# Line sums by TensorE, and a new order around three stages of a four-layer image kernel on eight cores

**Profiler page.** How to read it: one execution, slowest core, us unless ns; L and a number is a source line. 1 busy time by engine, 2 the same in 40 slices (tenths; PEclk the granted TensorE clock), 3 DMA queues, 4 the chain that set the end, 5 groups by cost and what they waited for, 6 DMA issues and landing times.

```text
span 224.6 us, 7414 instructions; the slowest of 8 cores (219.0 to 224.6 us)
## 1 busy us (share of the span) xinstructions
PE 195.6 (87%) x3082; PEld 120.4 (54%) x3082; DVE 151.1 (67%) x274; ACT 109.4 (49%) x152; POOL 24.9 (11%) x24
## 2 busy tenths in 40 slices
PE   5798799998959799789899996989889999998891
PEld 5564455564535488525544342464435999973330
DVE  2239888998899363667207798987667448887633
ACT  2134678886964780797434753000436312124462
POOL 0000123315000000000000002000037000001042
PEclk9999999999996999999969999999999999999997
DMA  5997345299100000000000999920000000000013
GB/s 74 321 295 269 121 168 188 70 261 340 66 0 4 3 0 0 1 3 3 3 6 0 306 290 318 363 128 3 0 0 3 3 7 3 6 3 0 1 50 140
DMA packets 3632, 21.45 MB, mean 96 GB/s; under 512 B 528, under 2 KB 784, under 8 KB 2064
## 3 DMA queue, kind: packets, MB, share of 16 engines
q1 hardware_dynamic: 3600, 20.98, 29.1%
HBM read 19.93 MB, written 1.05 MB: 93 GB/s over the span
## 4 chain that ended last, share of the span: by engine, by line
PE 58%; DVE 13%; ACT 11%; issue 11%; DMA 4%; POOL 1%; DVEq 0%; ACTq 0%; SPq 0%; POOLq 0%
PE ps L1008 58%; DMA WORK<-xall 4%; ACT WORK L465 3%; ACT WORK L370 2%; DVE WORK L614 1%; DVE st L736 1%; POOL gm L334 1%; ACT R L396 1%; DVE WORK L762 1%; DVE PAIRS L596 1%; DVE CSUM L646 1%; ACT JUNK L409 1%; DVE XBS L830 1%; ACT R L564 1%; DVE WORK L785 1%
## 5 line engine op out<-in xcount | busy, mean ns | idle before, releaser
L1008 PE MATMUL ps<-WORK,WT 64*64 64x512 f32 (+1 forms) x256 | 44.6, 623 | 4.3 <-ACT WORK L465 2.1
L465 ACT ACTIVATE WORK<-ps,BC 128x1024 f32<-128x1024 f32 x24 | 26.1, 1113 | 20.3 <-PE ps L1008 20.2
L1008 PE MATMUL ps<-BANDS 64*64 64x128 f32 x960 | 27.5, 270 | 0.3 <-issue 0.2
L1008 PEld LDWEIGHTS ps<-BANDS 64*64 64x64 f32 x960 | 26.7, 132 | 1.6 <-issue 1.5
L1008 PEld LDWEIGHTS ps<-WORK,WT 64*64 64x64 f32 (+1 forms) x256 | 13.1, 141 | 24.7 <-issue 24.4
L614 DVE TENSOR_TENSOR WORK<-WORK,R 128x2048 f32<-128x2048 f32 x8 | 18.3, 2288 | 1.9 <-ACT R L386 1.9
L1008 PE MATMUL ps<-WORK,P 64*64 64x256 f32 x256 | 17.4, 407 | 1.9 <-ACT R L396 1.0
L646 DVE TENSOR_REDUCE CSUM<-WORK 128x32 f32<-128x2048 f32 x8 | 18.2, 2276 | 0.0
L1008 PE MATMUL ps<-WORK,SHARE 128*32 128x256 f32 x256 | 15.9, 382 | 1.7 <-DMA WORK<-xall 1.3
L396 ACT ACTIVATE R<-ps 128x2048 f32<-128x2048 f32 x7 | 13.2, 1879 | 6.2 <-PE ps L1008 5.9
L1008 PE MATMUL ps<-WT,KC 128*128 128x256 f32 x56 | 14.3, 390 | 0.5 <-DVE LS L930 0.5
(11 more groups left out here) (155 smaller groups left out, 286.6 us busy)
## 6 DMA issues: line engine op xcount, KB each, us to landing
WORK<-xall SPq DMA_DIRECT2D x7, 1024.0 KB, 6.9
BANDS<-band SPq DMA_DIRECT2D x1, 3584.0 KB, 26.6
BANDS<-band SPq DMA_DIRECT2D x1, 2560.0 KB, 17.5
BANDS<-band SPq DMA_DIRECT2D x1, 1536.0 KB, 9.7
WT<-wmats SPq DMA_DIRECT2D x1, 1344.0 KB, 12.8
WORK<-xall SPq DMA_DIRECT2D x2, 512.0 KB, 7.5
XOWN<-xown SPq DMA_DIRECT2D x1, 1024.0 KB, 11.7
out<-WORK SPq DMA_DIRECT2D x4, 256.0 KB, 2.2
```

What stands on the lines that cost most here:

```text
L465: nc.scalar.activation(dst, unit(unit_of(job, s)), ACT.Silu, bias=BC[:, bias:bias + 1]).then_inc(out_of(job, s)[0], 1)
L1008: return nc.tensor.matmul(o, lhsT, rhs, start=start, stop=stop)
```

**Timings so far.**

| what | value |
|---|---|
| median of 3 runs | 226.4 us (223.94 to 226.46) |
| profiled execution, its own time | 226.66 us |
| span of its slowest core (6) | 224.6 us |
| spans of the 8 cores | 219.0 to 224.6 us |
| granted TensorE clock, mean by core | 0.979 to 0.996 |
| busy: TensorE / VectorE / ScalarE / GpSimd | 195.6 / 151.1 / 109.4 / 24.9 us |

**Computes.**

```python
x = x + _L0_conv_ref(_gn(x), ...)   # relu(P1 . x + 0.1 * P3 . mean(x)), then batch norm over all images
x = x + _L1_conv_ref(_gn(x), ...)   # dense silu blocks, a product of two embeddings, residual blocks
x = x + _L2_conv_ref(_gn(x), ...)
x = x + _L3_conv_ref(_gn(x), ...)   # three depthwise convolutions with gates, modulator, layer norm, projection

# layer 0, its end
x = jax.nn.relu(A1 + 0.1 * A3[..., None])
mean = x.mean(axis=(0, 2, 3), keepdims=True)
var = x.var(axis=(0, 2, 3), keepdims=True)
xn = (x - mean) * jax.lax.rsqrt(var + BN_EPS)

# layer 2: a convolution of three taps along h, and sums along both axes of the image
y = lax.conv_general_dilated(xc, W, window_strides=(1, 1), padding=[(1, 1), (0, 0)], ...) + b
agent_sum = jnp.sum(y, axis=3, keepdims=True)
time_sum = jnp.sum(y, axis=2, keepdims=True)
g = (agent_sum + time_sum - y) / scale
out = jax.nn.relu(g + res)
```

**Change tried.** Six things are changed.

1. First layer: the constant rows (`constants`) are written for chunks 0 and 2 only, once for each of the two banks; `row_factors` now writes only the rows of its four images and starts its sums anew. Chunk 6 takes `layer0` ahead of `row_factors`, as the earlier chunks do.
2. Batch norm: VectorE takes relu and sum of its half of the last chunk in one instruction, then squares that half itself, where ScalarE squared both halves. The copy of WPC comes after the sums, and TensorE's products of XOWN change their order to match.
3. To channels: the first pair's shift products stand in the middle of its turned products.
4. Third layer: the first pair's line sums are taken by TensorE (`line_products`, identity products that add up four interleaved partial sums in PSUM) and gathered by VectorE in one reduction (`gather_sums`), in the place of two reductions over the whole pair. `line_sums` is split in two, and VectorE's order is new.
5. TensorE's order there (JOBS) is new: `rw` and `rh` are the line products, `t` stands ahead of `yl` for the first pair, `l3` is cut into `l3c` and `l3g`, with `l3c` ahead of `yt` for the second pair; the unused products of `b2` and of `c2` are gone.
6. Last stage: `modulator(2)` stands between `variance(0)` and `variance(1)`.

```diff
--- before.py
+++ after.py
@@ -79,11 +79,12 @@
         ("s1", 1, 2), ("ein2", 0, None), ("s2", 0, 0), ("ein3", 0, None), ("ein", 1, 1), ("m0a", 0, 0), ("ein1", 1, None),
         ("s2", 1, 2), ("m0b", 0, 3), ("ein2", 1, None), ("m1p", 0, None), ("m1a", 0, 0), ("ein3", 1, None), ("m1b", 0, 3),
         ("m0a", 1, 2), ("op", 0, None), ("m0b", 1, 1), ("oa", 0, 0), ("m1p", 1, None), ("m1a", 1, 2), ("ob", 0, 3),
-        ("m1b", 1, 1), ("op", 1, None), ("b2", 0, None), ("oa", 1, 2), ("c2", 0, 3), ("ob", 1, 1), ("yu", 0, 0), ("yl", 0, None),
-        ("c2", 1, 2), ("t", 0, 3), ("yt", 0, None), ("yu", 1, 1), ("yl", 1, None), ("c3", 0, 3), ("t", 1, 2),
-        ("yt", 1, None), ("l3", 0, None), ("c3", 1, 3), ("l3q", 0, None))
-
-BUSY = {(0, 0): (1, 3), (1, 0): (0, 3), (1, 1): (2, 3)}
+        ("m1b", 1, 1), ("op", 1, None), ("rw", 0, None), ("oa", 1, 2), ("c2", 0, 3), ("rh", 0, None), ("ob", 1, 1),
+        ("yu", 0, 0), ("t", 0, 3), ("yl1", 0, None), ("c2", 1, 2), ("yl2", 0, None), ("yt", 0, None), ("yu", 1, 1),
+        ("yl1", 1, None), ("c3", 0, 3), ("yl2", 1, None), ("t", 1, 2), ("l3c", 0, None), ("yt", 1, None),
+        ("l3g", 0, None), ("c3", 1, 3), ("l3q", 0, None))
+
+BUSY = {(0, 0): (1, 3)}
 
 WARM = 17
 UNIT = {(job, s): u for job, s, u in JOBS}
@@ -402,12 +403,11 @@
                 nc.scalar.activation(R[:, 0:1024], unit(2), ACT.Relu,
                                      accum_out=xs[:, 0, NCH - 1:NCH]).then_inc(sem("relu_done"), 1)
 
-            def last_squares(u):
-                act.wait_ge(*((sem("last_relu"), 1) if u else (sem("relu_done"), NCH)))
-                act.wait_ge(sem("relu_sq"), NCH - 1 + u)
-                n = NCH - 1 + u
-                nc.scalar.activation(JUNK[:, 0:1024], R[:, 1024 * u:1024 * (u + 1)], ACT.Square,
-                                     accum_out=xs[:, 1, n:n + 1]).then_inc(sem("relu_sq"), 1)
+            def last_squares():
+                act.wait_ge(sem("relu_done"), NCH)
+                act.wait_ge(sem("relu_sq"), NCH - 1)
+                nc.scalar.activation(JUNK[:, 0:1024], R[:, 0:1024], ACT.Square,
+                                     accum_out=xs[:, 1, NCH - 1:NCH]).then_inc(sem("relu_sq"), 1)
 
             def copy_rows(ch):
                 act.wait_ge(sem("ct_mm"), ch + 1)
@@ -455,8 +455,7 @@
                 relu_squares(ch)
             copy_rows(NCH - 1)
             last_relu()
-            last_squares(0)
-            last_squares(1)
+            last_squares()
 
             nc.scalar.preload_act_table_set("silu_and_others")
 
@@ -706,20 +705,20 @@
             TS(CBR[:, :], ident, BC[:, CB:CB + 1], 0.5 * (H + W - 1) / scale, ALU.mult, ALU.mult).then_inc(sem("taps_set"), 1)
             link(TS(WPC[:, :], WT[:, WPI, :], BC[:, LG:LG + 1], None, ALU.mult))
             TT(CEN[:, :], ident, meanm, ALU.subtract).then_inc(sem("cen_set"), 1)
+
+
+            half = R[:, 1024:2048]
+            dve.wait_ge(sem("relu_mm"), NCH)
+            dve.wait_ge(sem("relu_sq"), NCH - 1)
+            TS(half, unit(3), 0.0, 0.0, ALU.max, ALU.add, accum_out=xs[:, 0, NCH:NCH + 1]).then_inc(sem("last_relu"), 1)
+            dve.wait_ge(sem("last_relu"), 1)
+            link(STT(out=SQ[:, 0, 0:1024], in0=half, scalar=1.0, in1=half, op0=ALU.mult, op1=ALU.mult,
+                     accum_out=xs[:, 1, NCH:NCH + 1]))
+            dve.wait_ge(sem("relu_sq"), NCH)
+            nc.vector.tensor_reduce(small[:, 0:2], xs[:, :, :], AX.X, ALU.add).then_inc(sem("bnsum_ready"), 1)
             dve.wait_ge(sem("wpc_mm"), 1)
             cp(WPC[:, :], ps[:, 0, 0:P])
             TT(PB2[:, :], ps[:, 1, 0:1], BC[:, PB:PB + 1], ALU.add).then_inc(sem("wpc_ready"), 1)
-
-
-
-            half = R[:, 1024:2048]
-            dve.wait_ge(sem("relu_mm"), NCH)
-            dve.wait_ge(sem("relu_sq"), NCH - 1)
-            TS(half, unit(3), 0.0, None, ALU.max).then_inc(sem("last_relu"), 1)
-            dve.wait_ge(sem("last_relu"), 1)
-            link(nc.vector.tensor_reduce(xs[:, 0, NCH:NCH + 1], half, AX.X, ALU.add))
-            dve.wait_ge(sem("relu_sq"), NCH + 1)
-            nc.vector.tensor_reduce(small[:, 0:2], xs[:, :, :], AX.X, ALU.add).then_inc(sem("bnsum_ready"), 1)
             dve.wait_ge(sem("bn_mm"), 1)
             link(TS(small[:, 8:10], ps[:, 4, 0:2], 1.0 / (B * W * C), None, ALU.mult))
             link(STT(out=small[:, 3:4], in0=small[:, 8:9], scalar=small[:, 8:9], in1=small[:, 9:10], op0=ALU.mult,
@@ -807,16 +806,24 @@
             def raw_sums(s, middle):
 
                 v = XBS[:, s, :].rearrange("p (h w) -> p w h" if middle else "p (h w) -> p h w", h=H)
-                if s == 0:
-                    dve.wait_ge(sem("sums_zero"), 1)
                 nc.vector.tensor_reduce(sums[:, s, 1, W * middle:W * (middle + 1)], v, AX.X, ALU.add
                                         ).then_inc(sem("raw_sums"), 1)
 
+            def gather_sums():
+
+                dve.wait_ge(sem("sums_zero"), 1)
+                dve.wait_ge(sem("line_mm"), 2)
+                nc.vector.tensor_reduce(sums[:, 0, 1, :], ps[:, 7, 0:8 * W].rearrange("p (n t) -> p n t", t=4), AX.X, ALU.add
+                                        ).then_inc(sem("raw_sums"), 1)
+
+            def line_means(s):
+                v, f = sums[:, s, :, :], gm[:, NS + s, :]
+                dve.wait_ge(sem("raw_sums"), 3 if s else 1)
+                link(TS(v[:, 1, :], v[:, 1, :], 1.0 / W, f[:, 0:1], ALU.mult, ALU.subtract))
+
             def line_sums(s):
 
                 g, v, f = rows(G(s)), sums[:, s, :, :], gm[:, NS + s, :]
-                dve.wait_ge(sem("raw_sums"), 2 * (s + 1))
-                link(TS(v[:, 1, :], v[:, 1, :], 1.0 / W, f[:, 0:1], ALU.mult, ALU.subtract))
                 link(TS(v[:, 1, :], v[:, 1, :], f[:, 3:4], float(W), ALU.mult, ALU.mult))
                 dve.wait_ge(sem("normed1"), s + 1)
                 TT(v[:, 0, H:H + W], v[:, 1, H:H + W], g[:, H - 1, :], ALU.subtract)
@@ -869,23 +876,24 @@
             add_x2(0)
             second_scaled(1)
             stats_x2(0)
-            raw_sums(0, 0)
+            add_second(1)
             factors(1, 0)
-            add_second(1)
+            gather_sums()
+            line_means(0)
             norm(1, 0, G(0))
-            raw_sums(0, 1)
+            line_sums(0)
             add_x2(1)
             stats_x2(1)
-            line_sums(0)
+            raw_sums(1, 0)
             factors(1, 1)
-            raw_sums(1, 0)
+            raw_sums(1, 1)
             norm(1, 1, G(1))
-            raw_sums(1, 1)
-            line_sums(1)
             for j in range(2):
                 add_x3(0, j)
                 stats_x3(0, j)
             stats(2, 0)
+            line_means(1)
+            line_sums(1)
             factors(2, 0)
             norm(2, 0, G4(0))
             for j in range(2):
@@ -1061,8 +1069,8 @@
                 if ch == 0:
                     pe.wait_ge(sem("ctc_ready"), 1)
                     pe.wait_ge(sem("p3_loaded"), 16)
-                for a in range(W4):
-                    mm(ps[quarter[a], bank, 256:512], PLUS[quarter[a], :], CTC[quarter[a], :], True, False)
+                for a in range(W4 if ch in (0, 2) else 0):
+                    mm(ps[quarter[a], bank, 256:512], PLUS[quarter[a], :], CTC[quarter[a], :])
 
             def row_factors(ch):
                 bank = rows_bank(ch)
@@ -1071,8 +1079,9 @@
                     for r in range(2):
                         for q in range(2):
                             k, at = 4 * q + n, 256 + 2 * H * n
-                            last = mm(ps[quarter[2 * r + q], bank, at:at + 2 * H], SUMA[pair[r], ch % 2, 32 * k:32 * (k + 1)],
-                                      P3[pair[r], k, :], False, n == W4 - 1)
+                            out = slice(H * (2 * r + q), H * (2 * r + q) + XCH)
+                            last = mm(ps[out, bank, at:at + 2 * H], SUMA[pair[r], ch % 2, 32 * k:32 * k + XCH], P3[pair[r], k, :],
+                                      True, True)
                 last.then_inc(sem("ct_mm"), 1)
 
             def add_rows(ch):
@@ -1123,7 +1132,7 @@
             sums0(4, 1)
             for ch in range(2, NCH):
                 constants(ch)
-                if ch < NCH - 2:
+                if ch < NCH - 1:
                     layer0(ch)
                     row_factors(ch)
                 else:
@@ -1154,13 +1163,13 @@
 
             keep_clock(3, 3)
             pe.wait_ge(sem("xown_loaded"), 16)
+            for k in range(WB):
+                turned(OV, k, 1, ident, k % 4 == 0, False)
+            pe.wait_ge(sem("bnsum_ready"), 1)
+            mm(ps[:, 4, 0:2], rowm, small[:, 0:2]).then_inc(sem("bn_mm"), 1)
             pe.wait_ge(sem("wpc_ready"), 1)
             for k in range(WB):
                 turned(OV, k, 0, ident, k % 4 == 0, False)
-            pe.wait_ge(sem("bnsum_ready"), 1)
-            mm(ps[:, 4, 0:2], rowm, small[:, 0:2]).then_inc(sem("bn_mm"), 1)
-            for k in range(WB):
```

(49 more changed lines are left out.)

**Predicted.** TensorE, ScalarE and VectorE share the chain at the first layer's end and batch norm; from second block to bands VectorE leads into TensorE. 0.6 + 0.95 + 0.2 + 0.25 = 2.0 us, from 226.4 to 224.3 us, range 221.5 to 226.8.

**Outcome.** Run time went up by 2.1%.

The changed kernel took 229.98 us (229.23 to 231.0, 4 runs) against 225.59 us before (223.94 to 226.46, 4 runs): a ratio of 1.0214 (95% interval 1.017 to 1.0258). It is slower, clear of the noise, by 2.1%; whether by more than 2% is open, as the interval reaches from 1.7 to 2.6%. 224.3 us had been forecast, and the time lies above the range of 221.5 to 226.8 us. Ratios are taken over the fast runs alone (in a slow run the cores of one die ran longer at a lower clock), so they are not exactly the quotients of the medians, which would be 1.0195 here.

The account below looks back on a forecast made before the run.

Parts of the forecast that it names:

- Line products: Third layer: sixteen identity products of 128 columns enter TensorE, about 2 us for eight; the first pair's norm comes barely earlier.
- the way to a slower kernel: Strided line products well over 2 us per eight, gather and last output product delayed, clock falling in the taps: 228.5 us.
- Context products ahead of the spread products: Third layer: two context products of 0.86 us stand before the second pair's spread products; 0.2 us gain left for the layer.
- The two reductions taken from VectorE: Third layer: reductions of 1.21 and 1.93 us leave VectorE; the second pair's additions gain about 1 us.
- First layer: Leaving out constant rows counts nothing; chunk 6's products, started about 1.2 us earlier, gain 0.6 us if the clock holds.
- Batch norm: VectorE's relu starts with ScalarE's, then VectorE squares its half; sum of sums near 81.55 instead of 82.50: 0.95 us.
- Last stage: A modulator product fills the variance's wait of 0.26 us: 0.25 us gain.
- The four terms: Gains for first layer 0.6, batch norm 0.95, line sums 0.2 and last stage 0.25 us, summed to 2.0 us.

**Why the prediction was wrong.**

**The main cause.** The kernel became slower by 2.1% because of the third layer's new form. With the third layer alone put back to its old form the kernel took 226.75 us against 225.59 before (ratio 1.0042, 1.0001 to 1.0083); with everything new it took 229.98 us (ratio 1.0214). In the traces the third layer grew by 2.44 us, mean of eight cores, and the stretch behind it, up to the first gelu of the bands (ScalarE's first instruction on the fourth layer's convolutions), by 1.06 us. Two things in it made most of that, each shown by mending it alone: line products that read in steps of 128 bytes, and two context products ahead of the spread products.

**Line products, the step that failed first.** The prediction gave eight identity products of 128 columns about 2 us, from eight others of that size in the trace before, and so had the first pair's norm come barely earlier. The first eight took 2.02 us, but the second eight, which read tokens 32 places (128 bytes) apart one after the other, took 3.75 us at the full granted clock, VectorE waited 2.41 us for them (core 2), and the norm came 9.76 us behind the add of x2 (the second block's result) instead of 7.79 us. With the second eight made to read 128 neighbouring tokens, and the gather to pick the sums apart, they took 2.03 us in the same place under the same loads of the bands, the norm came at 8.11 us, and the kernel took 227.08 us. The other 0.32 us are not theirs: the norm came at 8.11 us too with the third layer put back to its old form, behind a pause of VectorE that no run explains. The price of a matrix product was taken from its size, and its read form was left out of the sum, though the prediction named it as the way to a slower kernel, to 228.5 us. Of that way the strided products, the late gather and the late last output product (it started at 141.17 us on core 2, behind them) came true. The fall of the clock in the third layer's taps, which it also wanted, did not: the granted clock was 1.00 from 130 to 158 us on all eight cores, and it fell only behind the layer. The Trainium skill, page "SBUF — State Buffer", in its section on the DMA port swizzle, says that reads run at full rate when successive ones fall in the same line of 16 bytes, that a read which crosses to another line pays, and that for fp32 this lets four values go free. By that rule the first eight, in groups of four neighbouring float32, should run freely and the second eight, with every read in another line, should not, and the trace agrees: 2.02 and 3.75 us. All of them write their sums to PSUM in plain order, so the write has no part in the difference.

**Context products ahead of the spread products, the second step that failed.** The spread products bring the second pair's line terms into its output; the context products are the first of the fourth layer for the first pair. The prediction saw that two context products (0.86 us each) would stand ahead of the spread products, and a reduction ahead of the second pair's norm, against about 1 us of gain on VectorE, and wrote 0.2 us of gain for the layer all the same: no sum gives that term. The two context products took 1.95 us, and they wait for the first pair's norm (they started at 160.38 us on core 2), while what the spread products need was there by about 160.5 us. So the add of the second pair's output came 4.08 us behind that norm instead of 1.67. (The norm itself had moved up: it came 7.31 us behind the second pair's instead of 9.79, so the add came as late behind the latter as before, 11.39 us for 11.46, and nothing was gained by the earlier norm.) Worse, the work that could have filled TensorE's wait for the second pair's statistics was used up: it waited 1.91 us instead of 0.17, the granted clock fell to 0.50, and the sixteen context and gate instructions that follow took 8.80 us instead of 7.34. With only these two jobs exchanged the kernel took 226.32 us (ratio 1.0025, 0.999 to 1.006), the add came at 2.58 us, and the first gelu of the bands 9.28 us behind the last norm on all eight cores, against 10.34 on average. In the four kernels with the context products ahead (the changed one and three others) this last stretch was longer on seven, six, four and seven of eight cores; in the three changed ones with the spread products first, on none.

**The two reductions taken from VectorE.** They did leave it (151.1 to 148.4 us busy), and the second pair's add of x2 came 1.0 us sooner behind the norm, as forecast. That norm itself was 1.97 us later, so nothing was left. The second pair's norm behind its second reduction was seen in the prediction; putting the norm first brought that norm 0.9 us forward and the first pair's next norm 1.45 us back from it.

**First layer.** The prediction counted nothing for leaving out the constant rows, since they mostly lie under the relu, and 0.6 us for the new order of chunk 6 if the clock holds. The term put at nothing was the wrong one, twice over. The rows' own time did count: relu 0 to relu 5 took 34.22 us instead of 35.20, and 35.04 us came back when they were written again. And without them the clock did not hold. Chunk 7's products, which wait for the column sums, ran at the lowered clock on seven of eight cores, six of them behind a wait of TensorE of over 2 us (one had 1.23 us, with chunk 6 slow already), and relu 6 to relu 7 took 7.98 us instead of 6.20. In sum the first layer was 0.59 us longer where 0.6 had been expected as gain. That it is longer at all is not shown: from relu 0 to relu 7 the changed kernel took 49.62 us and the three others with the same first layer 48.83, 49.08 and 49.96 us, on either side of the 49.04 before, one profiled execution each. What is shown is that the gain did not come.

What the two edits do to the clock is plainer in a count: of the sixteen sets of products (chunks 6 and 7 on eight cores), how many ran slow. Before, chunk 6 was slow on five cores and chunk 7 on one; the prediction read the slowest core alone, where chunk 6 took 3.27 us. With the changed first layer it was ten in the changed kernel, and eight, eight and ten in the three others. With the rows written again in every chunk and the new order kept, it was two, both in chunk 7 (6.37 us), and relu 0 to relu 7 took 48.17 us: where the clock held, the order gave 0.87 us for the 0.6 forecast. With the old order and the rows left out, chunk 7 was at full clock on all eight, but chunk 6 slow on seven (8.35 us against 7.63). So the rows that looked unneeded had shortened TensorE's waits: with the new order, from 2.3 to 1.7 us ahead of chunk 6.

For a single core it cannot be told ahead: with the third layer put back, whose first layer is the changed kernel's own, one core ran chunk 7's products in 1.96 us behind a wait of 2.65 us, where a core of the changed kernel took 3.69 us behind 2.18 us. The Trainium skill, page "TensorE: Matmul & The Clock Gate", part 1, describes the gate as one of two rates, set by how busy the array has lately been. The trace agrees: the granted clock was 0.50 while core 2 ran chunk 7's products and the rows behind them (73.8 to 78.4 us) and 1.00 in the third layer, and 3.69 us against 1.96 is near the factor of two.

**Batch norm: right.** The prediction let VectorE start its relu with ScalarE's and square its own half, and forecast 0.95 us up to the sum of sums, and 0.96 was measured (3.75 to 2.79 us behind relu 7, on every core); 0.19 us of it went again, since the matrix product of the sums now starts only as the XOWN products ahead of it in TensorE's order end (83.71 us on core 2, for sums begun at 83.13). Through to the first norm 0.82 us were gained.

**Last stage: right in kind.** The prediction put a modulator product into a wait of 0.26 us and took 0.25 us. The product fills the wait, but the stage became only 0.13 us shorter. (The four terms sum to 2.0 us, which from 226.4 gives 224.4; the 224.3 of the forecast is a slip that changes nothing.)

**Whether that is all.** With chunk 6's old order, the flat second line products, the spread products first and the norm first, and all else of the change kept, the kernel took 223.68 us against 225.50 before (ratio 0.9926, 0.9898 to 0.9954). So the causes add up, and the kept parts are a gain of 0.7% where 0.9% had been forecast for the whole. No run joined these mends with the rows written again, which had given the shortest first layer. The norm first was no part of the gain. Two things stay open. The bands took 27.4 to 27.6 us on every core before, and 27.4 to 29.6 us after and in the other kernels, with pauses of 0.2 to 0.6 us about every 128th matrix product at full clock on some cores; no run was made on this. And the two single mends of the third layer gain about 4 us by the times of the runs (1.0214 to 1.0038 or 1.0025) where the traces have 2.9 and 2.3; each of the six other kernels gained more on the changed one by the times than by the traces, by 0.3 to 2.0 us, so the 2.1% may be somewhat high; which core is slowest, and whether it has both falls of the clock, differs from run to run, and the changed kernel itself was timed on another occasion than the mended ones.

**What to carry to other kernels.**

Price a matrix product by its moving operand's form as well as by its size: a step that leaves the neighbouring values for each column can nearly double it, and it is often possible to read straight and let the consumer do the permutation on a small result. Before moving a job ahead in an in-order queue, ask what it waits for, and what wait it was filling where it stood; a filler for a wait of two microseconds is worth its length and the clock behind it. Removing "free" work from an engine that is near a fall of its clock is not free: count the idle stretches that grow, and count them on all cores, as the slowest one alone does not show how often the clock falls.

**What the runs showed of the hardware.**

- Eight float32 identity products of 128 columns (16 instructions) took 2.02 us with a moving operand of groups of four neighbours, 2.03 us with 128 neighbours, and 3.75 us with neighbours 128 bytes apart.
- One VectorE instruction with relu and a running sum over 128x1024 from PSUM took 1.22 us, against 1.21 us without the sum; the read of the sum took a further 0.08 us.
- GpSimd's power of one column took 1.51 us while VectorE ran an addition of two SBUF operands at the same time, and 0.55 us where VectorE waited. Before, the first pair's norm started right behind it; in the changed kernel that norm waited for the line products, so the shorter power bought nothing there.
